# Expert stage with a transposed shared middle, top four from the eight largest, experts in two groups, and the last norm on three engines

## What was changed

The shared expert's middle is now made transposed, by `sgu` as the stationary side and 512 tokens at a time; the transposes between up and down are gone. The top four come from the eight largest scores (`max`) with a scan for ties, in place of the comparisons of all pairs. The logits are made tile by tile with `xT` as the stationary side. Tokens are found for experts 0 to 7, then their gathers start, and those of experts 8 to 15 are found within the expert pipeline. Shared output tiles 0 and 1 are made ahead of the experts, 2 to 5 between the groups and 6 to 15 behind them. The weight ring is eight deep and is filled in the norm's block; the store of the rows moves out of that block. The two tables are paired on GpSimd, added and measured on VectorE and normalised on ScalarE, by groups of four tiles, in the same block.

```diff
@@ loads, sync
-    RING = 4
+    RING = 8
+    LATE = E // 2
+    EARLY = 6
+            for e in range(RING):
+                sp.dma_start(wgu[:, e, :, :], w_gu[e, :, :, :]).then_inc(weights_in[e], 16)
+                sp.dma_start(wdown[:, e, :, :], w_down[e, :, :, :]).then_inc(weights_in[e], 16)
...
+            for c in range(GROUPS):
+                group = slice(PER * c, PER * (c + 1))
+                sp.dma_start(rows(x_rows)[:, group, :], Y[:, group, :]).then_inc(x_stored, 16)
...
@@ gpsimd
-            pool.wait_ge(route, ROUTE["token"])
-            AHEAD = RING + 2
-            for e in range(AHEAD):
+            pool.wait_ge(route, ROUTE["token0"])
+            for e in range(LATE):
                 gather(e)
-            for e in range(E):
-                if e + AHEAD < E:
-                    gather(e + AHEAD)
+            pool.wait_ge(cleared, 16 * 2 * GROUPS)
+            for e in range(LATE - 2):
                 scatter(e)
+            pool.wait_ge(route, ROUTE["token1"])
+            for e in range(LATE - 2, E):
+                for g in (LATE, LATE + 1) if e == LATE - 2 else (e + 3,):
+                    if LATE <= g < E:
+                        gather(g)
+                scatter(e)
+            for c in range(GROUPS):
+                pool.wait_ge(y_in[c], 32)
+                for t in range(PER * c, PER * (c + 1), 2):
+                    pool.tensor_tensor(y_even[:, t:t + 2, :], y_even[:, t:t + 2, :], y_odd[:, t:t + 2, :], ALU.add).then_inc(paired, 1)
@@ tensor
-            for t in range(TILES):
-                pe.wait_ge(gate_out, t // PER_BLOCK + 1)
-                last = pe.transpose(PV[:, t * E:(t + 1) * E], gateT[:, t * P:(t + 1) * P], ident[0:E, 0:E])
+            for t in range(TILES):
+                for k in range(KT):
+                    last = pe.matmul(PV[:, t * E:(t + 1) * E], xT[:, k, t * P:(t + 1) * P], gw[:, k, :], start=(k == 0), stop=(k == KT - 1))
...
+                for half, bank in enumerate(shared_banks(n)):
                     for k in range(KT):
-                        last = pe.matmul(S[:, (2 * t + half) % 4, 0:INNER_S], xT[:, k, t * P:(t + 1) * P],
-                                         sgu[:, k, half * INNER_S:(half + 1) * INNER_S], start=(k == 0), stop=(k == KT - 1))
+                        last = pe.matmul(bank[0:wide, :], sgu[:, k, half * INNER_S + at_:half * INNER_S + at_ + wide],
+                                         xT[:, k, c * BANK:(c + 1) * BANK], start=(k == 0), stop=(k == KT - 1))
...
-                for c in range(PIECES):
-                    last = pe.transpose(TP[0:HALF_I, 0, c * P:(c + 1) * P], s_mid[:, t % 2, c * HALF_I:(c + 1) * HALF_I], ident[:, :])
-                last.then_inc(s_turned, 1)
...
+            INFOS = {4: (0,), 5: (1,), 6: (2, 3), 7: (4,), 8: (5,), 9: (6,), 10: (7,)}
+            for n in range(len(UPS)):
+                shared_up(n)
+                if n == 2:
                     ranks()
+                for e in INFOS.get(n, ()):
+                    slot_info(e)
+            for t in range(2):
+                shared_down(t)
+            for s in range(E + 3):
+                for back, stage in ((1, up), (2, turn), (3, down)):
+                    if 0 <= s - back < E:
+                        stage(s - back)
+                if 1 <= s <= E - LATE:
+                    slot_info(LATE + s - 1)
+                if s == LATE:
+                    for t in range(2, EARLY):
+                        shared_down(t)
+                if s < E:
+                    x_turn(s)
+            for t in range(EARLY, TILES):
+                shared_down(t)
@@ vector
+            for t in range(TILES):
+                last = dve.max(best[:, t, :], score[:, t, :])
+            routed_step("best", last)
...
+            for e in range(LATE):
+                one_hot(e)
+                shared_mid(3 + e)
+            tokens(0)
+            shared_mid(11)
+            for t in range(2):
+                shared_add(t)
+            for s in range(1, E + 3):
+                if s <= E - LATE:
+                    one_hot(LATE + s - 1)
+                if 0 <= s - 1 < E:
+                    mid(s - 1)
+                if 0 <= s - 3 < E:
+                    weighted(s - 3)
+                if s == LATE:
+                    tokens(1)
+                    for t in range(2, EARLY):
+                        shared_add(t)
+            for t in range(EARLY, TILES):
+                shared_add(t)
...
+                    dve.tensor_tensor(Y[:, t, :], Y[:, t, :], y_even[:, t, :], ALU.add).then_inc(summed, 1)
...
@@ scalar
-                    act.activation(s_midT[:, t % 2, :, :], TP[0:HALF_I, 0, :].rearrange("p (c n) -> p c n", c=PIECES), ACT.Copy).then_inc(s_midT_done, 1)
...
+                for t in range(PER * c, PER * (c + 1)):
+                    act.activation(Y[:, t, :], Y[:, t, :], ACT.Identity, bias=offset[:, t:t + 1], scale=rstd[:, t:t + 1]).then_inc(tile_ready, 1)
```

More of the change, by code:

```diff
@@ L1415, in _, with expert_mix @@
             turn(HKV - 1, last=True)
-def expert_mix(nc, core, consts, gate_w, sw_gu, sw_down, w_gu, w_down, xT, x_rows, routed, meanwhile, afterwards):
-    Y, ident, S, TP, PV = core.Y, core.ident, core.S, core.TP, core.PV
+def expert_mix(nc, core, consts, gate_w, sw_gu, sw_down, w_gu, w_down, xT, x_rows, routed, out, meanwhile):
+    Y, S, TP, PV, ident = core.Y, core.S, core.TP, core.PV, core.ident
     HALF_I = INNER // 2
-    PIECES = INNER_S // HALF_I
-    RING = 4
+    INFO = 6
     NOWHERE = 4096.0
[L1427 to L1434, removed]
+    HOTS = 4
+    RING = 8
+    LATE = E // 2
+    EARLY = 6
+    SPANS = [(0, P), (P, P), (2 * P, INNER_S - 2 * P)]
+    UPS = [(c, j) for c in range(T // BANK) for j in range(len(SPANS))]
+    GROUPS, PER = 4, TILES // 4
+    EDGES = sorted({n * P for n in range(3)} | {n * HALF_I for n in range(INNER_S // HALF_I + 1)})
+    DOWN_PARTS = [(a // P, a % P, a // HALF_I, a % HALF_I, b - a) for a, b in zip(EDGES, EDGES[1:])]
     with ExitStack() as ctx:
@@ L1478, in expert_mix @@
         added = [sem(f"added{n}") for n in range(2)]
-        y_in = [sem(f"y_in{n}") for n in range(4)]
+        y_in = [sem(f"y_in{n}") for n in range(GROUPS)]
+        paired, summed, statistics, variance_done, root_done, inverse_done, offset_done, tile_ready, stored = (sem("last_" + n) for n in (
+            "paired", "summed", "statistics", "variance_done", "root_done", "inverse_done", "offset_done", "tile_ready", "stored"))
         ROUTE = {n: k + 1 for k, n in enumerate((
[L1482 to L1485, removed]
+            "top", "total", "total_inv", "score", "best", "above", "level", "wanted", "wanted_left", "count", "going", "level_going",
+            "chosen", "chosen16", "gain_raw", "gain_sum", "gain_eps", "gain_inv", "gain", "high", "high_rest", "middle", "middle_rest",
+            "low", "away", "slot",
+            "slots0", "token_a0", "token_b0", "token0", "gain_a0", "slot_gain0",
+            "slots1", "token_a1", "token_b1", "token1", "gain_a1", "slot_gain1"))}
         def loads(sp):
-            for n, to in (("iota", iota[:, :]), ("before", before[:, :]), ("lower", lower[:, :]),
-                          ("where", where[:, :, :].rearrange("p a t -> p (a t)"))):
+            for n, to in (("iota", iota[:, :]), ("before", before[:, :]), ("where", where[:, :, :].rearrange("p a t -> p (a t)"))):
                 sp.dma_start(to, consts[:, CONST[n][0]:CONST[n][1]]).then_inc(consts_in, 16)
@@ L1503, in _, with expert_out, shared_out @@
+        def expert_out(e):
+            return TP[:, 2, 0:D] if e % 2 == 0 else S[:, 3, 0:D]
+        def shared_out(t):
+            return S[:, 2 if t < EARLY else t % 3, 0:D]
         @block.sync
         def _(sp):
+            for c in range(GROUPS):
+                group = slice(PER * c, PER * (c + 1))
+                sp.dma_start(rows(x_rows)[:, group, :], Y[:, group, :]).then_inc(x_stored, 16)
             sp.wait_ge(zeroed, 1)
[L1506 to L1518, removed]
+            for to in routed:
+                for c in range(GROUPS):
+                    sp.dma_start(rows(to)[:, PER * c:PER * (c + 1), :], zeros[:, :].rearrange("p (t d) -> p t d", d=D)).then_inc(cleared, 16)
@@ L1519, in _ @@
+            for e in range(RING, E):
+                sp.wait_ge(up_done, e - RING + 1)
+                sp.dma_start(wgu[:, e % RING, :, :], w_gu[e, :, :, :]).then_inc(weights_in[e % RING], 16)
+                sp.wait_ge(down_done, e - RING + 1)
+                sp.dma_start(wdown[:, e % RING, :, :], w_down[e, :, :, :]).then_inc(weights_in[e % RING], 16)
             for n in range(2):
                 sp.wait_ge(added[n], 16 * E // 2)
-            for n in range(4):
-                for to, y in zip(routed, y_routed):
-                    sp.dma_start(y[:, 4 * n:4 * n + 4, :], rows(to)[:, 4 * n:4 * n + 4, :]).then_inc(y_in[n], 16)
+            for c in range(GROUPS):
+                for of, y in zip(routed, (y_even, y_odd)):
```

(185 more changed lines are left out.)

286 lines of the change are left out of this document (128 added, 158 removed).

## The program it belongs to

```python
scores = softmax(x @ gate_w.T)                      # x: (2048, 256), 16 experts
topk_w, topk_i = top_k(scores, 4)
topk_w = topk_w / (topk_w.sum(-1, keepdims=True) + 1e-20)
# the tokens of one expert in order of their number; those past place 128 are dropped
buf, wbuf = ...                                     # (16, 128): token numbers, weights
xg = xpad[buf]                                      # gather
gact = silu(einsum('ech,ehi->eci', xg, w_gate))     # inner width 176
mid = gact * einsum('ech,ehi->eci', xg, w_up)
eout = einsum('eci,eih->ech', mid, w_down) * wbuf[..., None]
y = zeros.at[buf].add(eout)                         # scatter-add
shared = silu(x @ sw_gate) * (x @ sw_up) @ sw_down  # inner width 352
x = layernorm(x + y + shared)
```

## Baseline

| | |
|---|---|
| time, median of 3 | 2032.9 us (2031.3 to 2039.15) |
| profiled execution, own time | 2031.87 us |
| its span | 2029.8 us |
| mean granted TensorE clock | 0.965 |
| last norm of the attention part and its turns | about 1815 to 1835 us |
| stretch 1860 to 1890: PE busy, DVE busy, clock | 27.34, 28.71 of 30 us, 1.00 |
| stretch 1890 to 1920: PE busy, DVE busy, clock | 30.00, 27.94 of 30 us, 1.00 |
| stretch 1950 to 1960: PE, DVE, POOL busy, clock | 8.12, 2.38, 7.54 of 10 us, 1.00 |
| stretch 1990 to 2000: PE, DVE busy, clock | 0.00, 0.00 of 10 us, 0.50 |
| stretch 2000 to 2030: PE, DVE, ACT busy | 0.00, 23.70, 2.10 of 30 us |

### One profiled run, no edit

One profiled execution on the slowest core, in us unless ns is written; L12 is line 12 of the kernel. 1 busy time (PEld: TensorE's weight loads), 2 busy tenths in 40 slices (PEclk: granted clock), 3 DMA queues, 4 the chain that ended last, 5 costly groups with the idle time before them and its releaser, 6 DMA issues. The chain is left out here.

```text
span 2029.8 us, 37793 instructions
## 1 busy us (share of the span) xinstructions
PE 1867.4 (92%) x12784; PEld 1671.9 (82%) x12784; DVE 1541.9 (76%) x3430; ACT 1365.7 (67%) x2758; POOL 1152.1 (57%) x843
## 2 busy tenths in 40 slices
PE   5999999999999999999999999864999999978971
PEld 4889988989889889899898899763899999975750
DVE  4788888888888888888888888766566666666825
ACT  3788888888878888888878788733555666543120
POOL 3787777877777777778777778601222322210061
PEclk8999999999999999999999999976999999999995
DMA  3787787887876777878778778611111110114075
GB/s 96 140 153 143 140 152 138 154 147 138 152 144 133 149 144 138 155 146 155 144 135 154 142 137 153 120 38 55 32 36 32 36 31 20 27 44 155 1 195 141
DMA packets 625380, 230.85 MB, mean 114 GB/s; under 512 B 576987, under 2 KB 597211, under 8 KB 625203
## 3 DMA queue, kind: packets, MB, share of 16 engines
q1 hardware_dynamic: 622131, 224.41, 55.7%
q0 software_dynamic: 3072, 4.20, 1.1%
HBM read 33.75 MB, written 10.49 MB: 22 GB/s over the span
## 5 line engine op out<-in xcount | busy, mean ns | idle before, releaser
L526 POOL TENSOR_TENSOR l_halves<-l_probs,l_halves 128x1024 f16<-128x1024 f32 (+7 forms) x384 | 603.6, 1580 | 209.4 <-ACT l_halves L702 207.2
L799 DVE TENSOR_REDUCE l_pT_lo<-l_turned 128x1024 fp32r<-128x1024 f16 (+1 forms) x320 | 349.7, 1106 | 39.9 <-PE PV L627 31.0
L714 ACT ACTIVATE l_pT_hi<-l_turned 128x1024 fp32r<-128x1024 f16 (+1 forms) x320 | 308.6, 970 | 68.4 <-PE PV L627 68.4
L702 ACT ACTIVATE l_halves<-l_probs 128x1024 f16<-128x1024 f32 (+7 forms) x384 | 307.2, 805 | 47.5 <-DMA l_turned<-l_halves 45.6
L625 PE MATMUL PV<-l_pT_hi,l_v_hi 128*128 128x256 f32 (+1 forms) x1152 | 324.0, 281 | 2.4 <-DVE l_a_lo L805 1.6
L626 PE MATMUL PV<-l_pT_lo,l_v_hi 128*128 128x256 f32 (+1 forms) x1152 | 325.7, 283 | 0.0
L627 PE MATMUL PV<-l_pT_hi,l_v_lo 128*128 128x256 f32 (+1 forms) x1152 | 324.9, 282 | 0.0
L777 DVE TENSOR_REDUCE l_part_max<-S 128x1 f32<-128x1024 f32 (+5 forms) x240 | 247.7, 1032 | 56.3 <-PE S L609 37.0
L693 ACT ACTIVATE l_probs<-S,l_neg_max 128x1024 f32<-128x1024 f32 (+5 forms) x240 | 229.8, 958 | 48.8 <-DVE l_neg_max L788 45.1
L1138 POOL TENSOR_TENSOR l_probs<-l_probs,l_row_inv 128x512 f32<-128x512 f32 x64 | 66.6, 1040 | 301.4 <-DVE l_row_inv L1361 301.4
L625 PEld LDWEIGHTS PV<-l_pT_hi,l_v_hi 128*128 128x128 f32 x1152 | 221.1, 192 | 6.6 <-issue 2.1
(11 more groups left out here) (281 smaller groups left out, 5529.0 us busy)
## 6 DMA issues: line engine op xcount, KB each, us to landing
l_swapped<-l_crossed SPq DMA_DIRECT2D x256, 128.0 KB, 2.5
l_swapped<-in_wqkv SPq DMA_DIRECT2D x16, 384.0 KB, 3.2
l_turned<-l_halves SPq DMA_TRANSPOSE x384, 4.3
moe_wgu<-in_w_gu SPq DMA_DIRECT2D x16, 352.0 KB
routed<-moe_zeros SPq DMA_DIRECT2D x4, 1024.0 KB, 8.5
moe_y_routed<-routed SPq DMA_DIRECT2D x8, 512.0 KB, 8.0
l_late_hi<-l_v_hi SPq DMA_DIRECT2D x28, 128.0 KB, 2.3
l_late_lo<-l_v_lo SPq DMA_DIRECT2D x28, 128.0 KB, 2.4
```

Of the source, the lines that this page charges most:

```text
L526: pool.tensor_tensor(halves[:, n % HALVES, 0:m, 1, :], probs[:, n % 3, 0:m * P].rearrange("p (n c) -> p n c", c=P), halves[:, n % HALVES, ...
L702: act.activation(halves[:, n % HALVES, 0:m, 0, :], probs[:, n % 3, 0:m * P].rearrange("p (n c) -> p n c", c=P), ACT.Copy).then_inc(halved_ ...
L714: act.activation(pT_hi[:, CHUNKS.index((j, g)) % 2, 0:m, :], turned[:, SHARES.index((j, g // 2)) % 3, start:start + m, 0, :, :].rearrange( ...
L799: dve.tensor_reduce(pT_lo[:, CHUNKS.index((j, g)) % 2, 0:m, :], turned[:, SHARES.index((j, g // 2)) % 3, start:start + m, 1, :, :].rearran ...
```

## A guess before measuring

It took three successive stretches behind 1815 us to set the time, TensorE being full before the first gather: 35 us won, 16 given back, 2 off for unseen waits, so 17 us less, 2016 us, range 2003 to 2028.

## Measured

Run time went down by 0.7%.

The changed kernel takes 2020.66 us (median of 7, 2017.79 to 2025.6) where the kernel before takes 2035.74 us (median of 7 beside it). The ratio is 0.993, with 0.9913 to 0.9947 as its 95% interval: faster by 0.7%. The forecast was 2016 us.

A forecast was written before the change was run, and what follows sets the result against it.

The forecast's parts named there:

- the three stretches: Behind 1815 us: up to the first gather (35 us won), experts (16 us given back), read-back and norm (2 us less at most).
- the 2 us it took off for unseen waits: In the sum of the forecast: 2 us of gain subtracted for waits not seen, leaving 17 us.
- First gather 35 us earlier: Ahead of the experts: TensorE keeps only ups, ranks and eight sums; first gather at 1895 us instead of 1929.58.
- the store was put at 3: Ahead of the first gather: the store leaves the barrier, worth some 3 us.
- The shorter top-four chain hides behind the ups: Ahead of the first gather: the shorter chain choosing the top four hides behind the shared ups; no size given.
- The experts stretch grows by 16 us, from 61 to 77: First gather to last scatter: one-hots, sums, six output tiles and waits for copies of turned rows give back 16 us.
- the price of 3.3 us a step in the second group: Experts stretch: 3.3 us a step after the middle, against 4.3 us a step for the first eight.
- the seam: Middle of the experts stretch, between the two groups: estimated at 8 us.
- The strongest way to the other side: Stall between the groups: TensorE's clock falls, late tiles and second group nearly double, kernel 2036 us; chance of slower 0.06.
- The tail shortens by 2 us at most, the ten shared tiles hide behind the read-back: Behind the last expert: ten output tiles, about 14 us, run beside a similarly long read-back; 2 us less at most.

The follow-up runs named there:

- the kernel with one group: The changed kernel with all 16 experts' tokens found before the first gather and gathers issued eight experts ahead: 2019.53 us, ratio 0.992.

## Afterwards

### Why the prediction was nearly right, and where it failed

The prediction gave 2016 us, and 2020.66 was measured; 2.8 of the 4.7 us between them are the kernel before, 2032.9 us in the forecast and 2035.74 beside the change. It had the signs of the three stretches, and that the number came so near is luck. The first gather came 6.5 us earlier than it said, the experts took 12.9 us more, the tail gave 3.8 us that the sum had left out, and the 2 us it took off for unseen waits have no place of their own: these add up to less than 1 us.

The main cause of the measured outcome: 41.5 us are won ahead of the first gather and 3.8 in the tail, and 28.9 are given back among the experts, about half of that in a ring of waits in the second group of experts that the change itself builds: GpSimd holds a gather back behind a scatter whose product TensorE makes late, and TensorE waits for that gather. With its gathers issued one expert earlier the kernel took 2003.84 us, with all of them ahead 2005.24, against 2020.66 as changed.

**First gather 35 us earlier.** It was 41.5 earlier, measured from the start of the norm's block. The reason given, that TensorE sheds the downs, the transposes and half the sums, fits the trace: TensorE was busy for all of the 57.6 us from the first logits to the first gather (at a granted clock of 0.91), and the ups took 46.1 us of busy time for 45 forecast. With all 16 experts' tokens found first, the first gather came 21.6 us later: that much is the second group's. This term was mis-sized by 6.5 us, and not by the runs' doing: its own parts do not add up to 35. The downs were 30.1 us, the transposes 9.8, the store was put at 3, the longer ups at 4 against, and the sums of 16 experts took 7.7 in the kernel before, so half of them 3.9:

```profile
L1608 PE MATMUL PV<-moe_info,moe_onehot 128*128 128x6 bf16 x256 | 7.7, 165 | 0.9 <-DVE moe_onehot L1789 0.9
```

That makes some 43 us, near the 41.5 measured; the 35 had no part that took the rest away. The store taken out of the barrier was worth 1.7 us (15.2 us from the mark to the first logits, 16.8 before) for the 3 forecast.

**The shorter top-four chain hides behind the ups.** It does, by 1.4 us, but only because it is short. With the comparisons of all pairs put back, TensorE waited 13.2 us for the choice and the kernel took 2035.54 us. The forecast could stand on this step, but it did not see that in this order of work, with the ranks early among the ups, most of the gain hangs on the choice being short.

**The experts stretch grows by 16 us, from 61 to 77.** This is the step that failed: it took 89.6 us, and the part of it that failed is the price of 3.3 us a step in the second group. The first group was better than forecast, 3.67 us a step for 4.3. The four shared output tiles between the groups, the seam, took 8 us as forecast. A step of the second group takes 3.23 us when gathers are ahead, but as changed a pair of experts took about 12 us. The forecast priced each engine's work in a step and took for granted that the gathered rows would be there. The order of the programs says otherwise: GpSimd issues the gather of expert e+3 behind the scatter of expert e-1; that product comes only in the step before the one that needs the gather; and between lie scale, scatter issue, gather issue and landing, about 7 us from 1935.92 to 1942.61. TensorE waited three times for a landing, 9.2 us together, and its granted clock fell to 0.73 in a stretch of 10 us. Four up matmuls then took 2.71 us, 1.45 at full clock. The waits are 9.2 of the 14.7 us that opening the ring took off this stretch; the other 5.5, an estimate by difference, I put to the slower clock.

**The strongest way to the other side** was a clock that falls in a stall at the seam. The clock fell, though in the ring and not at the seam, and it fell with the waits: with all gathers ahead it was 1.00 from 1915 us until TensorE was done, and TensorE did the same work. The shared tiles in the seam are part of why it held there: with none between the groups TensorE waited 5.8 us for the next gather, and the clock was 0.72 in that stretch. The Trainium skill, in "TensorE: Matmul & The Clock Gate", section "Loop structure matters more than you think", warns of a loop nest in which a DMA wait stands between matmuls, since TensorE then goes cold; this trace agrees, with 1.00 and no waits against 0.73 with them.

**The tail shortens by 2 us at most, the ten shared tiles hide behind the read-back.** They do: with all 16 tiles ahead of the experts the tail was 36.9 us for 35.7, and the kernel took 2038.42 us. The tail shortened by 3.8 us. With the norm put back on VectorE alone the kernel took 2022.46 us, no difference from 2020.66 that can be measured, and its tail was 37.4 us: so some 1.7 us come from the three engines and about 2 from what else changed there, the merged block as I take it. Part of why three engines bring so little is in the last section.

The transposed middle and the ring of eight weight buffers were not tried by themselves. The first's share of the 41.5 us is argued from busy times and not shown; of the second the traces show that TensorE's waits for weights among the experts, 2.0 us in the kernel before, are gone.

### What to carry to other kernels

When two engines each run a fixed program and pass work to each other, walk one round of the ring in both programs: which issue stands behind which wait, how long the way from one to the other takes, how many steps of slack the order leaves. Here one step of slack (3.2 us) stood against some 7 us from a product to the landed rows, and issuing each gather one expert earlier was worth 16.8 us, about as much as the whole rewrite had brought.

A step that "hides" should be named with its slack. The choice of the top four was ready 1.4 us before TensorE wanted it, and its longer form cost 13 us by the ratios and 15 by the medians.

Work moved into a gap (the shared tiles at the seam and in the tail) is free only as long as the gap is there, and taking it out again need not shorten anything.

### What the runs showed of the hardware that I had not expected

Work on GpSimd lengthens work on VectorE, and the other way round. While GpSimd pairs the tables, VectorE's four adds of 128x256 take 3.56 us, without it 1.43, and the root's input of 128x4 takes 0.74 for 0.17. The timeline, first of the changed kernel (the last line is after GpSimd's last add) and then of the one with the norm on VectorE:

```profile
1996.38 3.56 DVE L1852 TENSOR_TENSOR Y<-Y,moe_y_even 128x256 f32<-128x256 f32 x4
1996.49 2.07 ACT L1726 ACTIVATE Y<-Y,moe_offset,moe_rstd 128x256 f32<-128x256 f32 x4 [1.01 <-DVE moe_offset L1864]
1996.96 5.32 POOL L1578 TENSOR_TENSOR moe_y_even<-moe_y_even,moe_y_odd 128x512 f32<-128x512 f32 x4 [0.52 <-DMA moe_y_odd<-routed]
...
2002.87 1.43 DVE L1852 TENSOR_TENSOR Y<-Y,moe_y_even 128x256 f32<-128x256 f32 x4
```

```profile
1999.65 1.43 DVE L1848 TENSOR_TENSOR Y<-Y,moe_y_even 128x256 f32<-128x256 f32 x4
```

The statistics, which read one input, took 1.39 us for four tiles beside GpSimd's adds and 1.40 without. In the tail this lengthens VectorE's work by 4.3 us (3.2 in the adds of two groups, 1.1 in two operations of 128x4), which is an estimate from these rows; whether it alone eats the three engines' gain was not tried. The Trainium skill, in "SBUF — State Buffer", section "Who interferes with whom", says that a VectorE instruction with two inputs in SBUF contends with a GpSimd instruction that reads SBUF, and that the later one is held up; the adds agree.

The other way round, GpSimd's issue of an indirect DMA lengthens while a one-hot of 128x2048 runs on VectorE. In the changed kernel the gather at 1896.20 us was all but done when the first one-hot of the second group began (1897.08 to 1899.36), the next ran beside it:

```profile
1896.20 1.01 POOL L1551 DMA_INDIRECT moe_xg<-x_rows,moe_token  x1 [0.30 <-issue]
1897.51 2.73 POOL L1551 DMA_INDIRECT moe_xg<-x_rows,moe_token  x1 [0.30 <-issue]
```

Scatters of the first group took 2.81 us to issue for 1.6 in the second, and in the kernel with one group, where no one-hot runs beside them, all gathers behind the first took 1.0 to 1.06 us and all scatters 1.55 to 1.63. The one-hots themselves stayed at 2.28 us. The chain of the first group ran through TensorE and ScalarE and not through these issues, so here they seem to cost nothing; that was not tried.

The logits made tile by tile gained nothing: 64 loads and short matmuls took 9.75 us and the logits were read 9.8 us after TensorE's start on them, 9.5 before with 16 long matmuls, copies and turns. The granted clock was 0.66 from 1835 to 1850 us, 1.00 before, and the first 24 up matmuls took 12.9 us, where 8 later took 3.54. So some 2.3 us of the first stretch (12.9 less three times 3.54) went to that clock.
